# Two routing stages: an own semaphore for the gate's loads, ranks before the next score, and the norm between choice and places

### What does this kernel compute?

```python
x = x + _L0_xattn_ref(_layernorm(x, axis=-1), ctx_1024, ...)
x = x + _L0_ffn_ref(_layernorm(x, axis=-1), ...)
x = x + _L1_xattn_ref(_layernorm(x, axis=-1), ctx_1024, ctx_1024, ...)
x = x + _L1_ffn_ref(_layernorm(x, axis=-1), ...)

def _L0_ffn_ref(hidden_states, router_w, router_b, w1, w2):
    logits = x @ router_w + router_b
    route = jax.nn.softmax(logits, axis=1)
    max_prob = jnp.max(route, axis=1, keepdims=True)
    max_ind = jnp.argmax(route, axis=1)
    for e in range(num_experts):
        h = x @ w1[e]
        a, g = jnp.split(h, 2, axis=1)
        y = jax.nn.silu(a) * g @ w2[e]
        out = jnp.where((max_ind == e)[:, None], y, out)
    out = out * max_prob

def _L1_ffn_ref(x, W1, b1, W2, b2, gate_W, shared_W, shared_b, gamma, beta):
    probs = jax.nn.softmax(flat @ gate_W, axis=-1)
    topk_w, topk_idx = jax.lax.top_k(probs, 2)
    topk_w = topk_w / topk_w.sum(axis=-1, keepdims=True)
    out = 0.5 * jax.nn.gelu(flat @ shared_W + shared_b, approximate=False)
    ...
```

### What was edited?

The loads of the gate, its bias and the expert numbers count on a semaphore of their own (`gate_in`), in front of the other small loads; the first score and the first choice wait for it alone. The waits for the remaining small loads (`loaded`) move to the naming and to the shared products. TensorE's order has the ranks of chunk 0 ahead of the score of chunk 1. VectorE norms chunk c + 2 between the choice and the gates of chunk c, and no longer after its places.

```diff
--- before.py
+++ after.py
@@ -1619,7 +1619,7 @@
                  ).then_inc(b.w1_in[t % 2], 16)
 
 
-PE_ROUTE = (("T", 0), ("S", 0), ("T", 1), ("S", 1), ("N", 0), ("T", 2), ("N", 1), ("S", 2), ("T", 3), ("N", 2),
+PE_ROUTE = (("T", 0), ("S", 0), ("T", 1), ("N", 0), ("S", 1), ("T", 2), ("N", 1), ("S", 2), ("T", 3), ("N", 2),
             ("S", 3), ("N", 3))
 
 
@@ -1677,11 +1677,11 @@
         "loaded", "turned", "copied", "logit", "chain", "onehots", "carried", "ranked", "numbered", "twin", "placed"))
     shifted, exped, gated, shares, shared_out, totals, named, sent = (b.sem(n + x) for x in (
         "shifted", "exped", "gated", "shares", "shared_out", "totals", "named", "sent"))
-    summed, prepared = b.sem(n + "summed"), b.sem(n + "prepared")
+    summed, prepared, gate_in = b.sem(n + "summed"), b.sem(n + "prepared"), b.sem(n + "gate_in")
     b.initial = b.sem(n + "initial")
     SPARE = b.bank[7][:, E:E + E]
     rows = [xall[:, r * NT:(r + 1) * NT, :] for r in range(top)]
-    LOADS = 16 * (5 if l == 0 else 7)
+    LOADS, GATE_LOADS = 16 * (2 + 3 * l), 16 * (3 - l)
 
     def of_chunk(c):
         return slice(c * TC, (c + 1) * TC)
@@ -1701,12 +1701,13 @@
     with nc.Block() as block:
         @block.sync
         def _(sp):
-            sp.dma_start(gate_w, io[f"gate{l}"].rearrange("(c p) e -> p c e", p=P)).then_inc(loaded, 16)
-            sp.dma_start(iota_e, io["iota"][0:1, 0:E].to_broadcast([P, E])).then_inc(loaded, 16)
+            sp.dma_start(gate_w, io[f"gate{l}"].rearrange("(c p) e -> p c e", p=P)).then_inc(gate_in, 16)
+            if l == 0:
+                sp.dma_start(gate_b, io["gate_bias"].rearrange("(a n) -> a n", a=1)).then_inc(gate_in, 16)
+            sp.dma_start(iota_e, io["iota"][0:1, 0:E].to_broadcast([P, E])).then_inc(gate_in, 16)
             sp.dma_start(iota_rows, io["iota"][1:2, 0:T].to_broadcast([P, T])).then_inc(loaded, 16)
             sp.dma_start(iota_t, io["iota"][0:1, 0:T].to_broadcast([P, T])).then_inc(loaded, 16)
             if l == 0:
-                sp.dma_start(gate_b, io["gate_bias"].rearrange("(a n) -> a n", a=1)).then_inc(loaded, 16)
                 sp.dma_start(b.acc[0][0:S, :].rearrange("(t p) d -> p t d", p=P), b.x[:, :, :]).then_inc(b.initial, 16)
             else:
                 sp.dma_start(shared_w, io["shared_w"].rearrange("(c p) n -> p c n", p=P)).then_inc(loaded, 16)
@@ -1760,7 +1761,7 @@
 
                 pe.wait_ge(copied, DC * (c + 1))
                 if c == 0:
-                    pe.wait_ge(loaded, LOADS)
+                    pe.wait_ge(gate_in, GATE_LOADS)
                 if c >= 2:
                     pe.wait_ge(shifted, c - 1)
                     pe.wait_ge(onehots, c - 1)
@@ -1816,6 +1817,7 @@
             pe.wait_ge(numbered, NCH)
             pe.matmul(SPARE, b.ones[:, :], carry[:, NCH - 1, :], start=True, stop=True).then_inc(totals, 1)
             if l == 1:
+                pe.wait_ge(loaded, LOADS)
                 for c in range(NCH):
                     share(c)
 
@@ -1927,6 +1929,7 @@
             def name():
 
                 dve.wait_ge(totals, 1)
+                dve.wait_ge(loaded, LOADS)
                 link(dve.tensor_tensor(fills[:, :, :],
                                        SPARE.rearrange("p (e a) -> p e a", a=1).to_broadcast([P, E, NT]),
                                        iota_rows[:, 0:NT].rearrange("p (a n) -> p a n", a=1)
@@ -1949,14 +1952,14 @@
 
             norm(0)
             norm(1)
-            dve.wait_ge(loaded, LOADS)
+            dve.wait_ge(gate_in, GATE_LOADS)
             dve.wait_ge(prepared, 3)
             for c in range(NCH):
                 choose(c)
+                if c + 2 < NCH:
+                    norm(c + 2)
                 gates(c)
                 place(c)
-                if c + 2 < NCH:
-                    norm(c + 2)
             name()
             if l == 1:
                 for c in range(NCH):
```

### What does the profiler show before the change?

How to read it: one execution, slowest core, us unless ns; L and a number is a source line. 1 busy time by engine, 2 the same in 40 slices (tenths; PEclk the granted TensorE clock), 3 DMA queues, 4 the chain that set the end, 5 groups by cost and what they waited for, 6 DMA issues and landing times. The chain is left out here.

```text
span 2188.4 us, 34441 instructions
## 1 busy us (share of the span) xinstructions
PE 2017.6 (92%) x12728; PEld 1041.5 (48%) x12728; DVE 1327.4 (61%) x2176; ACT 1204.3 (55%) x1686; POOL 656.2 (30%) x338
## 2 busy tenths in 40 slices
PE   7899999999999669999689999999999977899993
PEld 4422222322322569999413333333333226899993
DVE  6588888888888522222497887887887625211114
ACT  3499889889889201111316766676776650333331
POOL 2566666666666211111402002001000006312121
PEclk9899999999999679999869999999999996999997
DMA  8512121121210666665540000000100017766663
GB/s 256 202 48 95 47 92 61 47 96 51 78 71 1 200 231 217 217 217 176 130 103 16 21 11 11 22 14 1 30 16 1 1 26 255 207 175 188 176 188 109
DMA packets 112594, 224.65 MB, mean 103 GB/s; under 512 B 15246, under 2 KB 77582, under 8 KB 106414
## 3 DMA queue, kind: packets, MB, share of 16 engines
q1 hardware_dynamic: 95118, 198.94, 27.4%
q0 software_dynamic: 12528, 18.93, 4.5%
q10 hardware_dynamic: 4784, 4.59, 0.7%
HBM read 153.56 MB, written 68.34 MB: 101 GB/s over the span
## 5 line engine op out<-in xcount | busy, mean ns | idle before, releaser
L1564 ACT ACTIVATE arena<-psum 128x512 f32<-128x512 f32 x832 | 434.7, 603 | 238.1 <-PE psum L1356 237.5
L960 DVE TENSOR_SCALAR arena<-psum 128x1024 f32<-128x1024 f32 x416 | 492.7, 1220 | 110.9 <-PE psum L922 110.9
L1388 DVE TENSOR_REDUCE arena<-psum 128x1 f32<-128x802 f32 (+1 forms) x512 | 481.7, 985 | 102.1 <-PE psum L1285 100.0
L836 POOL TENSOR_TENSOR arena<-arena 128x2048 f32<-128x2048 f32 x112 | 402.6, 3600 | 223.1 <-DVE arena L960 223.1
L872 PE MATMUL psum<-arena 128*32 128x512 f32 x3328 | 401.3, 598 | 2.7 <-ACT arena L991 2.5
L991 ACT ACTIVATE arena<-arena 128x2048 f32<-128x2048 f32 x208 | 383.7, 1895 | 0.9 <-POOL arena L836 0.9
L2058 PE MATMUL psum<-arena 128*128 128x128 f32 x2720 | 318.4, 277 | 3.4 <-DVE arena L2147 3.4
L2058 PEld LDWEIGHTS psum<-arena 128*128 128x128 f32 x2720 | 317.6, 194 | 7.5 <-issue 4.6
L1285 PE MATMUL psum<-arena 99*128 99x512 bf16 (+2 forms) x1024 | 272.9, 350 | 17.4 <-DVE arena L1388 15.5
L1356 PE MATMUL psum<-arena 102*128 102x512 bf16 x832 | 268.6, 386 | 4.8 <-ACT arena L1564 3.4
L2105 POOL DMA_INDIRECT acc<-arena x62 | 95.8, 1546 | 449.1 <-DVE arena L2173 248.6
(11 more groups left out here) (210 smaller groups left out, 1209.2 us busy)
## 6 DMA issues: line engine op xcount, KB each, us to landing
arena<-in_w SPq DMA_DIRECT2D x55, 1024.0 KB, 5.1
arena<-in_w SPq DMA_DIRECT2D x23, 2048.0 KB, 8.0
sorted_in<-xnT SPq DMA_DIRECT2D x64, 512.0 KB, 5.0
arena<-q_parts SPq DMA_DIRECT2D x192, 64.0 KB, 2.3
arena<-sorted_in SPq DMA_DIRECT2D x62, 129.0 KB, 2.1
arena<-k_parts SPq DMA_DIRECT2D x18, 416.0 KB, 7.9
k_parts<-arena SPq DMA_DIRECT2D x12, 416.0 KB, 3.4
q_parts<-arena SPq DMA_DIRECT2D x15, 256.0 KB, 4.2
```

The costliest lines, as they stand in the source:

```text
L836: pool.tensor_tensor(unit(ering, place(c, v, NE)), p, p, ALU.mult).then_inc(squared_pool, 1)
L960: dve.tensor_scalar(unit(pring, place(c, v, NN))[:, 2 * QC * (i % 2):2 * QC * (i % 2 + 1)], pair(i), 1.0, 1.0, ALU.add, ALU.max).then_inc( ...
L1388: dve.tensor_reduce(mx2[:, m // 2, m % 2:m % 2 + 1], slot[k][:, 0:hi - lo], AX.X, ALU.max).then_inc(mread, 1)
L1564: act.activation(ring[:, i % NW, :], b.bank[i % NS1][:, :], ACT.Exp).then_inc(exped, 1)
```

### How long did it take before?

| what | value |
|---|---|
| time, median of 3 runs | 2190.57 us (2189.94 to 2192.93) |
| the profiled execution's own time | 2191.2 us |
| its span | 2188.4 us |
| PE busy (TensorE matmul) | 2017.6 us, 92% |
| DVE busy (VectorE) | 1327.4 us, 61% |
| ACT busy (ScalarE) | 1204.3 us, 55% |
| POOL busy (GpSimd) | 656.2 us, 30% |
| mean granted TensorE clock | 0.944 of full speed |
| DMA | 224.65 MB, mean 103 GB/s |

### Did it help?

Change in run time: -0.33%.

The changed kernel takes 2184.8 us (median of 7 runs, 2182.4 to 2186.1). The ratio is 0.9967, 95% interval 0.9956 to 0.9978: 6.9 us faster, where 5.5 us were forecast. The profiled execution of the changed kernel took 2185.95 us, one of its slower ones, with a span of 2183.8 us and a mean granted clock of 0.947.

The account below looks back on a forecast made before the run. Routing was taken as a serial stage, bound by VectorE and TensorE in layer 0 and GpSimd's scatters in layer 1. 5.5 us from layer 0 and none from layer 1 gave 2190.6 - 5.5 = 2185.1 us, range 2182.5 to 2188.5.

Parts of the forecast that it names:

- The chain of layer 0: Layer 0's routing: norm 2 fills the 4.57 us wait for ranks, so choice 3 starts near 765.8, not 771.26, 5.5 us earlier.
- pass of VectorE: Layer 0's routing: choice 2.1, norm 5.1, gates and place 1.0 make 8.2 us; pass 1 ends near 758.4.
- Steps that keep their length: Layer 0 after choice 3: chunk 2 scattered by 769.5, before place 3 near 769.6; naming and first weight load move along.
- Layer 1: Layer 1's routing, bound by GpSimd's 32 scatters: 0.9 us gained, norm's 5.1 against 4.6 given up, so no net gain.
- The way to the other side: Place 0 slips 2 us in layer 1, first expert tiles lose 3, weight load costs layer 0's 5.5: about 2195.5 us; slower 0.04.

### Why was the prediction right, and where its size was off?

**What made the kernel faster.** The change makes the kernel 6.9 us faster (2191.73 to 2184.8 us, ratio 0.9967, interval 0.9956 to 0.9978). Nearly all of it is layer 0's routing, which shrinks from 60.58 to 54.18 us. In each chunk VectorE makes the choice and needs TensorE's ranks to place it. Before the change the norm of the chunk after next came only behind the place, and in the first chunk VectorE stood still for 4.57 us, as TensorE made the score of chunk 1 before the ranks. That this wait is gone is the main cause. The norm in the gap is enough for it: with this one move alone the stage took 54.71 us, and the kernel ran in 2186.32 us, at a ratio of 0.9974. The moved norm also fills two shorter waits of VectorE, for ScalarE's exponential ahead of the gates of chunks 0 and 1, 1.2 us of the 6.4 us. In the trace before they were:

```profile
744.45 0.19 DVE L1909 TENSOR_REDUCE arena<-arena 128x4 f32<-128x32 f32 x1 [0.37 <-ACT arena L1741]
...
757.97 0.19 DVE L1909 TENSOR_REDUCE arena<-arena 128x4 f32<-128x32 f32 x1 [0.82 <-ACT arena L1741]
```

**The chain of layer 0.** The prediction built this stage step by step: norm 2 in the wait, a pass of VectorE of 8.2 us, TensorE's turn, ranks and score behind the second pass, the last choice 5.5 us earlier. The order was right; its size was off: the last choice starts 6.4 us earlier (34.83 us after the stage's start for 41.26). The mis-sized term is the pass of VectorE. It measures 7.72 us in the first chunk (742.17 to 749.89) and 7.83 in the second: the choice 2.00 for 2.1, the norm 4.89 for 5.1, gates and place 0.83 for 1.0. The norm of 5.1 us had been read where its small operations were stretched up to 0.42 us, and gates and place follow each other more closely once neither waits. Two passes that are 0.4 to 0.5 us shorter than said make nearly all of the missing 0.9 us.

**Steps that keep their length.** The prediction said that the scatters of chunk 2 end before place 3, and that naming and the first weight load move along. The first held with more room than the 0.1 us that was reckoned: GpSimd ended chunk 2 at 768.43 us and had been idle for 1.22 us when chunk 3 came. The weight load kept its place too: it started 11.4 us ahead of the first turn in both traces (772.98 to 784.34 us, for 779.23 to 790.58).

**Layer 1.** The prediction said no net gain: 0.9 us from the earlier score 0 and 4.6 us from the removed wait against a norm of 5.1 us ahead of place 0. Measured are 0.35 us at the first scatter and 0.45 us for the stage. The balance was right though both its sides were too large: the score came 0.92 us earlier, the norm took 4.9 us, and the rest of the way from choice 0 to place 0 became 4.4 us shorter (3.90 us of it the wait for the ranks). That GpSimd's 32 scatters set this stage was tested by leaving the norm behind the places in layer 1 alone: the first scatter came 4.5 us sooner than with the whole change, the stage took 64.01 us for 68.88, and the kernel ran in 2180.38 us, although VectorE reached the choice of chunk 2 later, by 2.6 us. The change thus gives back in layer 1 what its ranks' order gains there: with that order alone layer 1's routing took 65.42 us. In the Trainium skill, "DMA: Bandwidth & Descriptors", section "Anatomy of one DMA", the fixed cost of a GpSimd DMA is about 2.0 us and mostly completion, and descriptor generation is called small. The shortest landing of the 48 scatters in the changed kernel's trace, 2.4 us, fits that (the median is 4.8 us). But the landing is not what bounds this stage: it is the time that GpSimd itself is busy with each scatter of 128 rows, 0.97 us with 0.30 us between them, 1.27 us apiece. The prediction read the 41.7 us from the first to the last scatter as scatters alone; 31 steps of 1.27 us are 39.4 us, and most of the rest is two copies of a chunk's rows, 1.05 us each, that GpSimd makes in between.

**Parts that do not add up.** In layer 0 the norm's move alone saved 5.9 us, the ranks' order alone 4.2 us, both with the gate's semaphore 6.4 us. They remove one and the same wait. Over the whole kernel the ranks' order alone was as fast as all three parts together (2184.83 us), since it saves 3.9 us in layer 1, where the moved norm takes that back. The gate's semaphore alone left the last choice of layer 0 where it was and let score 0 of layer 1 start 0.9 us earlier.

**The way to the other side did not come.** The prediction feared a later place 0 in layer 1, a weight load that meets layer 0's scatters, and a slow TensorE behind the earlier shared products. The first two did not show: the first scatter of layer 1 came 0.35 us earlier, and the hand-over of layer 0 kept its length. The third did not show as a price of the change either. TensorE did stand idle for 14.07 us ahead of layer 1's experts, where it was 6.23 us, but its granted clock was at 0.50 at the end of the idle time in the kernel before as well, and the first 32 matmuls took 5.53 us for 6.33. The changed kernel's trace has 1.68 us more in one group of 16 matmuls (5.40 for 3.72 us, granted clock 0.68 for 1.00, so part of it ran at 1.2 GHz and not at 2.4). So have the kernels with the ranks' order or the semaphore alone, where the idle time stayed at 6.5 to 6.9 us, and the kernel with the norm's move alone has not, with the longest idle time of all (14.63 us). What makes the clock fall there stays open. The prediction's range of 2182.5 to 2188.5 us was left for such things.

### What carries over to other kernels?

When an engine waits in a serial chain for another one, look for independent work to put there, and for an order of the other engine that ends the wait; try them one by one, as they may remove the same wait. Then ask in each place what the moved work now stands in front of: the same move that saved 5.9 us where VectorE was the chain held up the engine that bound the stage in the other layer, and leaving it out there was worth about another 4 us (ratios 0.9967 and 0.9948, times 2191 us). Where one engine runs without a gap to the end of a stage, only its first start counts.

### What did the runs show of the hardware?

TensorE's granted clock can fall behind a short wait inside a busy stretch, when TensorE is at work again. After waits of 1.55, 1.95 and 2.01 us for the rows of tile 2 the next 16 matmuls took 3.72 us at a granted clock of 1.00; after 2.31, 2.68 and 2.71 us they took 5.40 us, at a granted clock of 0.68; in all six waits the clock itself was still at 1.00. The longer waits stood where the clock had risen earlier in the first 32 matmuls (5.53 us for 6.33, mean granted clock 0.67 for 0.58), so the changed kernel's trace gained 0.8 us and then lost 1.7. Which of the two the fall hangs on is not shown. The first 32 matmuls themselves took from 5.53 to 6.55 us from trace to trace. The Trainium skill, "TensorE: Matmul & The Clock Gate", section "What's actually happening", says that the number of slow matmuls at a start varies from run to run of one kernel; the six traces agree with that, as far as kernels that differ only ahead of this stage can show it.

A wait for several small loads costs what the last one takes, and that varies. Where score 0 of layer 1 waited for all loads it started 8.66, 9.08 and 9.17 us after the stage's start; where it waited for the gate's alone, it started after 7.73 to 7.74 us, released by ScalarE's copy and not by a load.
